# Edge weights of a graph layer: a row loaded once and spread by TensorE, where a DMA had broadcast it

### Which function is being tuned?

```python
ef = relu(edge_attr @ We1 + be1) @ We2 + be2          # [edges, 128]
tw = sigmoid(edge_weight[:, None] @ Wt + bt)          # Wt is [1, 128]
ef = ef * tw
msg = relu(concatenate([x[src], ef], axis=1) @ Wn1 + bn1) @ Wn2 + bn2
out = segment_sum(msg, dst) + x
```

### What does the change do?

The edge weights of a quad are loaded as one row on partition 0, without the broadcast. Wt is loaded once as a row of 128. TensorE multiplies the two, with one row of contraction, into PSUM bank 7, ahead of the We2 product of the same quad, and the sigmoid reads that bank in place of the broadcast in SBUF; its scale by a column of Wt falls away and the bias stays. The fp32 matmul has the same 512 columns as those at L1499 and L1503.

```diff
-        ewB = T3[:, RB * QE:2 * RB * QE].rearrange("p (r c) -> p r c", r=RB)
+        ewR = T3[0:1, RB * QE:2 * RB * QE].rearrange("p (r c) -> p r c", r=RB)
+        WtR = T3[0:1, 2 * RB * QE + RB * 4 * EC:2 * RB * QE + RB * 4 * EC + C]
...
# SyncE: load(q, r)
-                        sp.dma_start(ewB[:, r, :], ew[bass.ds(q * QE, QE)].rearrange("(o e) -> o e", o=1)
-                                     .to_broadcast([P, QE])).then_inc(s_ew[r], 16)
+                        sp.dma_start(ewR[:, r, :], ew[bass.ds(q * QE, QE)].rearrange("(o e) -> o e", o=1)
+                                     ).then_inc(s_ew[r], 16)
...
+                sp.dma_start(WtR, Wt).then_inc(s_b["wt"], 16)
...
# ScalarE: edge(q, r, k)
                     if e is not None:
-                        rr, kk = slot(r, k, 2)
-                        act.wait_ge(s_ew[rr], 16 * (kk + 1))
+                        act.wait_ge(s_b["arg"], e + 1)
                         need(act, s_b["efs"], e)
-                        act.activation(twS, ewB[:, rr, :], ACT.Sigmoid, bias=cols[:, 4:5],
-                                       scale=cols[:, 3:4]).then_inc(s_b["tw"], 1)
+                        act.activation(twS, ps[7][:, :], ACT.Sigmoid, bias=cols[:, 4:5]).then_inc(s_b["tw"], 1)
...
# TensorE: edge(q, r, k), between the Wn1 product and the We2 product
                     if e is not None:
+                        rr, kk = slot(r, k, 2)
+                        pe.wait_ge(s_ew[rr], 16 * (kk + 1))
+                        need(pe, s_b["tw"], e)
+                        passed(pe, "pe")
+                        pe.matmul(ps[7][:, :], WtR, ewR[:, rr, :], start=True, stop=True).then_inc(s_b["arg"], 1)
                         pe.wait_ge(s_b["r1"], e + 1)
                         need(pe, s_b["efs"], e)
                         pe.matmul(ps[2][:, :], wE2[:, :], r1S, start=True, stop=True).then_inc(s_b["ef"], 1)
...
+                pe.wait_ge(s_b["wt"], 16)
                 run_edges(pe, edge)
```

More of the change, by code:

```diff
@@ L253, in build @@
         s_b = {n: sem("edge_" + n) for n in ("at", "atc", "h1", "r1", "ef", "tw", "efs", "z", "zs", "h", "oh",
-                                             "agg", "acc", "idx", "cl")}
+                                             "agg", "acc", "idx", "cl", "wt", "arg")}
         s_share = sem("shares_ready")
@@ L468, in load @@
                                  attr[e0 + full * P:EDGES, :]).then_inc(s_at[r], 16)
-                    sp.dma_start(ewB[:, r, 0:TAIL], ew[e0:EDGES].rearrange("(o e) -> o e", o=1)
-                                 .to_broadcast([P, TAIL])).then_inc(s_ew[r], 16)
+                    sp.dma_start(ewR[:, r, 0:TAIL], ew[e0:EDGES].rearrange("(o e) -> o e", o=1)
+                                 ).then_inc(s_ew[r], 16)
+                sp.dma_start(WtR, Wt).then_inc(s_b["wt"], 16)
                 for q in range(RB):
@@ L1202, in edge @@
                         dve.memset(atB[:, RB - 1, :], 0.0)
-                        dve.memset(ewB[:, RB - 1, :], 0.0).then_inc(s_b["cl"], 1)
+                        dve.memset(ewR[:, RB - 1, :], 0.0).then_inc(s_b["cl"], 1)
                 run_edges(dve, edge)
```

### What did one profiled run look like?

One profiled execution on the slowest core, in us unless ns is written; L12 is line 12 of the kernel. 1 busy time (PEld: TensorE's weight loads), 2 busy tenths in 40 slices (PEclk: granted clock), 3 DMA queues, 4 the chain that ended last, 5 costly groups with the idle time before them and its releaser, 6 DMA issues.

```text
span 2321.6 us, 45131 instructions
## 1 busy us (share of the span) xinstructions
PE 1983.7 (85%) x12602; PEld 1315.6 (57%) x12673; DVE 1234.2 (53%) x2842; ACT 664.3 (29%) x1433; POOL 1608.1 (69%) x1692
## 2 busy tenths in 40 slices
PE   6588888888888888888778989889988999989984
PEld 5366566666565656556564555555555555555553
DVE  5455555555555555555465555555455555555555
ACT  5111111111111111111144333434343434434344
POOL 4677777777777777777006777777777777777771
PEclk9799988998898998989669999999999999999997
DMA  7533223223232222232126454545545555445442
GB/s 196 137 84 84 82 83 83 82 77 80 83 82 83 82 76 82 82 83 64 31 72 153 128 133 127 133 129 131 130 130 129 131 133 127 132 128 132 130 115 67
DMA packets 251926, 245.45 MB, mean 106 GB/s; under 512 B 143119, under 2 KB 189200, under 8 KB 251886
## 3 DMA queue, kind: packets, MB, share of 16 engines
q1 hardware_dynamic: 197214, 134.38, 21.1%
q0 software_dynamic: 53648, 109.59, 19.1%
q10 hardware_dynamic: 1024, 0.98, 0.2%
HBM read 229.77 MB, written 10.27 MB: 103 GB/s over the span
## 4 chain that ended last, share of the span: by engine, by line
POOL 30%; PE 29%; issue 24%; DVE 7%; DMA 2%; DVEq 2%; ACT 1%; POOLq 1%; SPq 0%; ACTq 0%
POOL T L605 26%; PE ps L1354 8%; PE ps L1339 6%; PE ps L1346 5%; PE ps L1389 5%; POOL G L572 4%; PE ps L1393 3%; DVEq L1002 2%; DVE R L1053 1%; DVE E L995 1%; ACT V L720 1%; DMA T<-in_x 1%; DVE XM L1057 1%; DVE st L1075 1%; PE ps L1413 1%
## 5 line engine op out<-in xcount | busy, mean ns | idle before, releaser
L605 POOL DMA_INDIRECT T<-y_rows,idx x832 | 792.4, 952 | 373.3 <-issue 371.5
L572 POOL DMA_INDIRECT G<-hi_rows,idx x832 | 805.2, 968 | 281.0 <-issue 265.4
L1486 PE MATMUL ps<-G 128*128 128x64 f32 x1664 | 228.5, 281 | 100.0 <-ACT G L794 97.5
L1339 PE MATMUL ps<-ident,G 128*128 128x128 f32 x832 | 200.2, 327 | 132.0 <-issue 47.6
L794 ACT ACTIVATE G<-G 128x512 f32<-128x512 f32 x208 | 131.0, 630 | 611.8 <-DVE G L1180 611.8
L995 DVE TENSOR_TENSOR E<-ps,V 128x512 f32<-128x512 f32 x208 | 142.6, 686 | 283.4 <-ACT V L720 282.2
L1486 PEld LDWEIGHTS ps<-G 128*128 128x128 f32 x1664 | 202.9, 192 | 148.6 <-ACT G L794 119.6
L1180 DVE TENSOR_TENSOR G<-ps,T 128x512 f32<-128x512 f32 x208 | 143.9, 692 | 256.9 <-DMA T<-y_rows,idx 254.2
L720 ACT ACTIVATE V<-ps 128x512 f32<-128x512 f32 x208 | 124.3, 598 | 542.1 <-PE ps L1346 537.8
L1354 PE MATMUL ps<-E,AwP 128*32 128x128 f32 x1940 | 250.5, 300 | 11.9 <-DVE E L995 11.6
L1339 PEld LDWEIGHTS ps<-ident,G 128*128 128x128 f32 x832 | 114.1, 157 | 221.4 <-issue 219.2
(11 more groups left out here) (147 smaller groups left out, 2233.0 us busy)
## 6 DMA issues: line engine op xcount, KB each, us to landing
T<-in_edge_weight SPq DMA_DIRECT2D x207, 256.0 KB
Dbc<-block_destinations SPq DMA_DIRECT2D x69, 384.0 KB
T<-in_edge_attr SPq DMA_DIRECT2D x207, 128.0 KB, 2.3
G<-hi_rows,idx POOLq DMA_INDIRECT x832, 2.5
T<-y_rows,idx POOLq DMA_INDIRECT x832
T<-in_x SPq DMA_DIRECT2D x12, 448.0 KB, 8.0
link<-scan_destinations SPq DMA_DIRECT2D x70, 56.4 KB
y_rows<-T SPq DMA_DIRECT2D x7, 448.0 KB, 3.2
```

The source lines that it names most:

```text
L572: pool.indirect_dma_start(out=G[:, s, t * C:(t + 1) * C], out_offset=None, in_=hi_d[:, :], in_offset=bass.IndirectOffsetOnAxis(ap=idx[:, s ...
L605: pool.indirect_dma_start(out=Yb[:, r, t * C:(t + 1) * C], out_offset=None, in_=y_d[:, :], in_offset=bass.IndirectOffsetOnAxis(ap=idx[:, r ...
L1339: pe.matmul(U[j][:, i * P:(i + 1) * P], G[:, s, t * C:(t + 1) * C], ident[:, :], is_transpose=True, start=(i == 0), stop=False, skip_group ...
L1486: ins = pe.matmul(ps[4][:, 0:W], hS[:, i * C:(i + 1) * C], ohB[:, i * W:(i + 1) * W], start=(i == 0), stop=(i == 3))
```

### What were the times without the change?

| | before |
|---|---|
| median of 3 executions | 2326.7 us (2326.34 to 2334.67) |
| the profiled execution, its own time | 2323.38 us |
| its span in the trace | 2321.6 us |
| mean granted TensorE clock | 0.923 |
| TensorE busy | 1983.7 us (85%) |
| VectorE busy | 1234.2 us (53%) |
| ScalarE busy | 664.3 us (29%) |
| GpSimd busy | 1608.1 us (69%) |
| moved by DMA | 245.45 MB, mean 106 GB/s |
| loads of edge weights (L459) | 207, 256.0 KB each |

### Faster or slower?

Slower: a run takes 4.4% more time than it did.

| | before | after |
|---|---|---|
| ratio of times, 95% interval | 1 | 1.0445 (1.0424 to 1.0465) |
| median of 10 executions | 2326.84 us | 2488.61 us (2428.22 to 2499.01) |
| the profiled execution, its span | 2323.38 us, 2321.6 us | 2502.17 us, 2500.4 us |
| TensorE busy | 1983.7 us (85%) | 2272.6 us (91%) |
| GpSimd busy | 1608.1 us (69%) | 1601.5 us (64%) |

The ratio puts the kernel after at about 2430 us, 104 us over the 2326.84 us of before; the median of its ten executions is higher because six of them took 2483.92 to 2499.01 us, as did the profiled one with 2502.17 us, in which TensorE's granted clock was 0.50 (the lower of its two levels) for the first part of the edge loop, and the ratio leaves these out.

The account below looks back on a forecast made before the run. The prediction took GpSimd's gathers (5.03 us a quad) as the bound, passing to TensorE at 4.26 + 0.95 to 1.06 = 5.21 to 5.32 us; 37 to 60 us over 208 quads, plus short waits, gave 2380 us, range 2358 to 2412.

Parts of the forecast that it names:

- the bottleneck moved as forecast: Edge loop: TensorE's quad becomes 5.21 to 5.32 us, above the gathers' 5.03 us, so the bottleneck moves to TensorE.
- the product's price: TensorE, each quad: one added fp32 matmul of 512 columns, put at 0.95 to 1.06 us.
- The gathers set the pace before: Loop over 208 quads: GpSimd's gathers at 1.258 us each, four making a quad of 5.03 us, set the pace.
- The broadcast and the sigmoid give nothing: Edge loop: 254 KB of broadcast writes a quad that no step awaits, and perhaps 0.1 us off a sigmoid with slack.
- The new dependence of the sigmoid costs little: ScalarE: the sigmoid starts after the new product; the ReLU behind it still ends about 1 us before the next aggregation.
- the short waits that the prediction allowed a little for: Edge loop: a little more than 37 to 60 us, for short waits a full TensorE no longer hides.
- One row should cost the same, since the columns stream through all the same: TensorE's new product: one row of contraction steps like existing products of 128 or 64 rows, 0.95 to 1.06 us.
- the forecast loss: Edge loop: the stage gets 0.18 to 0.29 us a quad longer, over 208 quads 37 to 60 us.

### Why was the prediction wrong: the bottleneck moved as forecast, the product's price was too low?

**The cause of the measured outcome.** The change made the kernel slower by 4.45% (4.24 to 4.65%), 104 us, because it gave TensorE 1.24 us more work in each of 208 quads, where it had 0.77 us to spare behind GpSimd's gathers: 0.85 us for the product over full rows and 0.39 us for two weight loads that its single row kept from running ahead. TensorE's quad went from 4.26 us to 5.50 us, above the gathers' 5.03 us, and (5.50 - 5.03) x 208 is 98 us of the 104. A trace at full clock bears it out: with the change in place, less the semaphore increment ahead of the product (1.0431), the 207 steps from the first aggregation to the last took 1135.9 us, against 1037.6 us before; the other 6 us were not looked into. With the product alone added to the kernel before, read by nobody, the ratio was 1.0416; with everything of the change but the product it was 0.9987 (0.9971 to 1.0004).

**The gathers set the pace before: right.** Four of them took 5.03 us, and the kernel with all but the product kept that. With the product made cheap, in bf16, TensorE's quad grew by 0.50 us to 4.76 us, still below the gathers, and nothing was lost (ratio 0.9965).

**The broadcast and the sigmoid give nothing: right.** The sigmoid fell from 802 to 687 ns and the DMA share of the loop from 0.51 to 0.28, both off the path. With both in place and the product left out the kernel took 2324.25 us.

**The new dependence of the sigmoid costs little: right.** The product that nothing reads cost the same within the intervals (1.0416 against 1.0445), and between 1300 and 2200 us TensorE waited for nothing; the short waits that the prediction allowed a little for did not come.

**"One row should cost the same, since the columns stream through all the same": the step that failed.** The prediction added 0.95 to 1.06 us, the step of an existing product, and came to 5.21 to 5.32 us a quad; measured were 5.50. The streaming does cost the same (the matmul records of 1, 64 and 128 rows had means of 640, 641 and 645 ns), and a weight load takes as long by itself too. What differs is when the load begins. A load ran under the matmul before it only where both had the same number of rows of contraction. The one-row product stands between two of 128 rows, so its own load and that of the We2 product behind it both lay open. The comparison that shows it: with the product padded with zeros to 128 rows, at the same place, its step was 0.86 us and the quad 5.11 us (ratio 1.0111, 2349.6 us). Of the 1.24 us of the change, 0.85 us (5.11 - 4.26) is the product over full rows and 0.39 us (5.50 - 5.11) the two open loads. Only what passes the spare 0.77 us costs time, so an error of 0.18 to 0.29 us in a term of about 1 us about doubled the forecast loss, from 0.18 to 0.29 us a quad to 0.47.

The Trainium skill, "TensorE: Matmul & The Clock Gate", section "LDWEIGHTS (loading the stationary operand)", states that the time of a weight load goes by its columns and not by its rows of contraction. The traces agree: the loads of 128 columns had means of 183, 185 and 188 ns for 1, 64 and 128 rows, and those of 64 columns and 128 rows 111 ns. The Trainium skill, "TensorE: Matmul & The Clock Gate", section "Step-by-step: what each phase is for", says that weight loads are pulled ahead of running matmuls where row groups do not conflict or where the load goes to the background buffer; here the loads that ran ahead were those between matmuls of equal rows.

**The sign was in the rows read.** Before the change, two products of 512 columns stepped by 0.95 us (128 rows) and 1.06 us (64 rows), and this was taken as a spread. It was a difference of kind: the weight-load rows show that the loads for the 64-row product and for the transposes behind it began only with their matmuls (1260.88 and 1261.94 us), and those for the We2 product and the aggregation 0.11 us ahead.

**What stays open.** That equal rows are the condition is seen in every kind of pair of matmuls in the edge loop, where TensorE did not wait for another engine (128 after 128, 64 after 64 and 1 after 1 ahead; 1 after 128, 128 after 1, 64 after 128, 64 after 1 and 128 after 64 not). But the pairs of 64 and of 1 row are the two halves of one fp32 product, and no run set two such products side by side or changed the 64-row product. Moved behind the We2 product, the one-row product made a quad of 5.31 us at full clock, and the kernel was no faster (ratio 1.0474), as the granted clock dipped to 0.50 and 24 of 207 quads took 7.0 us; why it dipped there was not tried. The bf16 kernel's gathers were a little faster (944 against 953 ns each); 9 ns over 832 gathers is 7.5 us of its 8.1 us (0.35%) gain. Why is not known.

### What carries over to other kernels?

Before adding a product to an engine that is second in line, measure the step of its quad without waits, take the spare time, and price the product with its weight loads: a product with few rows among products of 128 also uncovers the load of its successor, about 0.2 us each in fp32 here. Where the operand can be padded with zero rows, the full 128 rows were cheaper than one. And look at the weight-load rows of the trace, where a load that begins with its matmul, and not ahead of it, marks such a place.

### What did the runs show of the hardware?

An fp32 product of 512 columns and 128 weights stepped by 0.86 us with its own and the next weight load running ahead, by 0.95 us with the next one open, and by 1.05 to 1.06 us with both open; in bf16 with one row and both open by 0.31 us. Where TensorE waited for no other engine, a weight load ran ahead of its matmul behind a matmul of as many rows (128, 64 or 1; 0.43 us ahead behind one of 512 columns), and not behind one of another number (it began with its matmul, to 0.005 us). Taking away the semaphore increment of TensorE's sequencer ahead of a matmul changed nothing (1.0431 against 1.0445). A TensorE whose records show no gap was not always at full clock: with the one-row product behind the We2 product the mean granted clock was 0.74 from 1540 to 1545 us and 0.91 from 1545 to 1550 us, with 0.50, the lower of its two levels, from 1543 to 1545 us. TensorE's records were busy for all of the 5 us before at 1.00, and the quad took 6.97 us in place of 5.31.
